# Two tiles of dense steps in flight at once, and turned one-hots made a stage earlier

### What does this kernel compute?

```python
hn = graph_norm(layernorm(x))                                  # per graph of 125 nodes
Q, K, V = (relu(segment_sum((hn @ W[etype])[src], dst) + b) for W, b in ...)   # 9 relations
score = exp(clip(sum(K[src] * Q[dst], -1) / sqrt(32), -10, 10))   # 8 heads
attn  = segment_sum(score * V[src], dst) / (segment_sum(score, dst) + 1e-6)
h2    = graph_norm(attn @ O_w + O_b)
x     = x + relu(h2 @ ffn1_w + ffn1_b) @ ffn2_w + ffn2_b
r     = layernorm(x)
mix   = softmax(r @ Wr + br)                                   # 8 experts
for e in range(8):                                             # three layers each
    y_e = relu(bn(relu(bn(r @ W1[e] + b1[e])) @ W2[e] + b2[e])) @ Wo[e] + bo[e]
out   = x + sum(mix[:, e] * y_e)
```

### Which lines change?

The dense steps of a tile are laid over 80 half blocks instead of 40: the normalizations, the attention's output product, the feed-forward and the router over the first 40 or so (NORMS), the 24 expert products over the next 37. While the messages of tile s run, the first part of tile s-1 and the experts of tile s-2 are laid between them, and each engine has its own list of half blocks (PE_AT, ACT_AT, DVE_AT, POOL_AT). Each of the two streams has its own semaphores and tiles of its own; the first has PSUM banks 6 and 7, the experts have banks 4 and 5, where before products took both pairs in turn, and an expert product now waits for each bank by itself and finishes one bank before it takes the other. The turned one-hots are compared out in the convolution, once per graph, stored to a table in HBM and loaded from there beside Q; the rows of node numbers for 128 partitions are no longer loaded in the third stage. After the last messages two bodies of dense steps remain. The diff, cut to its core:

```diff
+                lrow = t["lrow"].rearrange("(w e) -> w e", e=WIN)
+
+                def load_loc(graph, k):
+
+                    sp.dma_start(locb[k][:], lrow[bass.ds(graph * BPG, BPG), :].unsqueeze(1).broadcast_to([BPG, BN, WIN])
+                                 ).then_inc(loc_loaded[k], 16)
+
+                def store_graph(graph, k, more):
+
+                    sp.wait_ge(kv_ready, graph + 1 + C_RING)
+                    sp.dma_start(t["kv"][bass.ds(graph * GN, GN), :], kvo[k][:]).then_inc(stored, 16)
+                    sp.wait_ge(q_low, graph + 1)
+                    sp.sem_inc(sync_ticks)
+                    sp.dma_start(t["qt"][bass.ds(graph * GN, GN), :, :], qo[k][:]).then_inc(stored, 16)
+                    sp.wait_ge(turned_ready, graph + 1)
+                    sp.sem_inc(sync_ticks)
+                    sp.dma_start(t["hotT"][bass.ds(graph * GN, GN), :], turned[k][:]).then_inc(stored, 16)
+                    if more:
+                        load_loc(graph + 2, k)
+                    sp.wait_ge(stored, 48 * (graph + 1))
+                    sp.sem_inc(kvo_free)
+
...
+                def turn_hot(graph, g):
+
+                    v.wait_ge(loc_loaded[g % 2], 8 * (graph - g % 2 + 2))
+                    v.wait_ge(kvo_free, graph + 1)
+                    v.tensor_scalar(turned[g % 2][:], locb[g % 2][:], t["nid"][0:GN, :], None, ALU.is_equal
+                                    ).then_inc(turned_ready, 1)
...
                 def body(graph, g):
 
+                    turn_hot(graph, g)
...
-WHEN = {"attnT": 4, "o": 6, "up_0": 9, "up_1": 10, "down": 13, "rowsT": 16, "route": 18, "l1_0": 18, "l1_1": 19, "mixT": 20,
-        "l2_0": 21, "l1_2": 22, "l2_1": 23, "l3_0": 24, "bo_0": 24}
-for _n, _x in enumerate(CHAIN[6:]):
-    WHEN[_x] = 25 + _n * 14 // 18
-    if _n == 1:
-        WHEN["bo_1"] = WHEN[_x]
-PRODUCTS = list(WHEN)
...
+LAYERS = {x: HALVES + n * 37 // len(CHAIN) for n, x in enumerate(CHAIN)}
+PE_AT = {"attnT": 4, "o": 8, "up_0": 20, "up_1": 23, "down_0": 28, "down_1": 29, "rowsT": 35, "route": 39,
+         "mixT": 44, "bo_0": 45, "bo_1": 46, **LAYERS}
+ACT_AT = {"attnT": 5, "o": 9, "gn_std": 13, "gn_hi": 17, "up_0": 21, "up_1": 24, "ln_std": 32, "rowsT": 36, "mix_exp": 41,
+          "mixT": 45, **{x: n + 1 for x, n in LAYERS.items() if x[:2] != "l3"}}
+DVE_AT = {"attnT": 6, "g_stats": 10, "g_sums": 12, "g_scale": 14, "g_out": 16, "g_low": 18, "x_bias": 21, "x1": 30, "r_stats": 31,
+          "r_out": 33, "rowsT": 37, "logit": 40, "mix": 42, "mixT": 46, "bo_0": 47, "bo_1": 48,
+          **{x: n + 2 for x, n in LAYERS.items() if x[:2] == "l2"}, **{x: n + 1 for x, n in LAYERS.items() if x[:2] == "l3"}}
+POOL_AT = {"up_0": 22, "up_1": 25, **{x: n + 2 for x, n in LAYERS.items() if x[:2] == "l1"}}
...
-            locb = [sb(f"loc_rows{k}", [128, BPG * WIN], F16) for k in range(2)]
-            hotT = [sb(f"hot_nodeT{k}", [128, WIN], F16) for k in range(2)]
...
-        pair = [t["psum"][:, 4:6, :], t["psum"][:, 6:8, :], t["psum"][:, 0:1, :]]
-
-        PAIR = {"attnT": 0, "o": 1, "up_0": 0, "up_1": 1, "down": 0, "rowsT": 1, "route": 1, "mixT": 2, "bo_0": 2, "bo_1": 2}
-        for n, x in enumerate(CHAIN):
-            PAIR[x] = n % 2
+        norm_bank, expert_bank, mix_bank = t["psum"][:, 6:8, :], t["psum"][:, 4:6, :], t["psum"][:, 0, :]
+        bank_of = lambda p: norm_bank if p in NORMS else expert_bank if p in CHAIN else mix_bank
...
-            schedule(None, lambda b, h: edges_step(0, b, h), None, late)
-            with eng.Fori(0, NS - 2) as i:
-                schedule(i, lambda b, h: edges_step(i + 1, b, h), product, late)
-            schedule(NS - 2, lambda b, h: edges_step(NS - 1, b, h), product, late)
+            body(0, None, None)
+            body(1, 0, None)
+            with eng.Fori(0, NS - 3) as i:
+                body(i + 2, i + 1, i)
+            body(NS - 1, NS - 2, NS - 3)
             for b in range(2):
                 for half in range(2):
                     edges_step(NS, b, half)
-            schedule(NS - 1, None, product, late)
+            body(None, NS - 1, NS - 2)
+            body(None, None, NS - 1)
...
                         sp.sem_inc(ticks)
-                        sp.wait_ge(ht_ready, BPG * (graph - 1))
-                        sp.sem_inc(ticks)
-                    sp.dma_start(locb[k % 2][:], row(t["lrow"][bass.ds(graph * BPG * WIN, BPG * WIN)], 128)
-                                 ).then_inc(loc_loaded[k % 2], 16)
                     for part in range(2):
+                        sp.dma_start(hotT[k % 2][64 * part:64 * part + BN],
+                                     t["hotT"][bass.ds(graph * GN, GN), :].rearrange("(j p) e -> p j e", p=BN)
+                                     ).then_inc(q_loaded[k % 2], 16)
                         sp.dma_start(qw[k % 2][64 * part:64 * part + BN],
...
+                    with sp.Fori(0, NS - 3) as s:
+                        load_rows(s + 1)
+                        for k in range(2, TG):
+                            load_graph(s + 2, k)
+                        store_rows(s)
+                        for k in range(TG, TG + 2):
+                            load_graph(s + 2, k)
...
-                def turned_hot(s, b):
-
-                    n = BS * s + b
-                    graph = b // BPG
-                    if b % BPG == 0:
-                        v.wait_ge(loc_loaded[graph % 2], 16 * (TG // 2 * s + graph // 2 + 1))
-                    v.wait_ge(q_ready, n + 1)
-                    v.tensor_scalar(hotT[b % 2][:], locb[graph % 2][:, (b % BPG) * WIN:(b % BPG + 1) * WIN], t["nid"][:], None,
-                                    ALU.is_equal).then_inc(ht_ready, 1)
...
+                    def free(bank):
+
+                        if last is None:
+                            if bank == 0:
+                                st = DV.norms if p in NORMS else DV.experts
+                                e.wait_ge(st.sem, st.before(s))
+                        elif p not in CHAIN:
+                            if bank == 0 and last in TAKEN:
+                                wait(*TAKEN[last])
+                        elif last[:2] == "l3":
+                            wait(DV, f"{last}_add{bank}")
+                        else:
+                            wait(AC, f"{last}_{bank}")
+
                     if p == "attnT" or p == "rowsT":
...
+                        for mm in range(KC):
+                            free(mm)
+                            for k in range(KC):
                                 m = parts3(bk[:, mm, 0:TT], lambda pw: w(k, pw, m0 + mm), lambda pa: x(k, pa),
                                            k == 0, k == KC - 1)
```

More of the change, by code:

```diff
@@ L685, in conv_fast @@
         qo = [sb(f"qo{k}", [GN, 2, D], F16) for k in range(2)]
+        locb = [sb(f"loc_rows{k}", [GN, WIN], F16) for k in range(2)]
+        turned = [sb(f"turned_hot{k}", [GN, WIN], F16) for k in range(2)]
+        loc_loaded = [sem(f"loc_rows_loaded{k}") for k in range(2)]
+        turned_ready = sem("turned_hot_ready")
         q_low, sync_ticks = sem("q_low"), sem("sync_ticks")
@@ L716, in _ @@
                     sp.dma_start(bias[:, k * D:(k + 1) * D], row(a[f"{n}_bias"], GN)).then_inc(lb, 16)
-                with sp.Fori(0, NG // 2) as i:
-                    for g in range(2):
[L719 to L725, removed]
+                lrow = t["lrow"].rearrange("(w e) -> w e", e=WIN)
[15 more added lines that the diff above has]
+                    sp.sem_inc(kvo_free)
+                for k in range(2):
+                    load_loc(k, k)
+                with sp.Fori(0, NG // 2 - 1) as i:
+                    for g in range(2):
+                        store_graph(2 * i + g, g, True)
+                for graph in range(NG - 2, NG):
+                    store_graph(graph, graph % 2, False)
             @block.gpsimd
@@ L1191 @@
[L1191 to L1197, removed]
@@ new lines @@
+POOL_AT = {"up_0": 22, "up_1": 25, **{x: n + 2 for x, n in LAYERS.items() if x[:2] == "l1"}}
+in_order = lambda at: sorted(at, key=lambda x: at[x])
+NORMS = ("attnT", "o", "up_0", "up_1", "down_0", "down_1", "rowsT", "route", "gn_std", "gn_hi", "ln_std", "mix_exp", "g_stats",
+         "g_sums", "g_scale", "g_out", "g_low", "x_bias", "x1", "r_stats", "r_out", "logit", "mix")
+halves = lambda x, n: [f"{x}_{n}0", f"{x}_{n}1"]
+PE_OF = {x: [x] for x in in_order(PE_AT)}
+ACT_OF = {x: [f"{x}_0", f"{x}_1"] if x[:2] in ("up", "l1", "l2") else [x] for x in in_order(ACT_AT)}
@@ new lines @@
+ACT_OF.update({"attnT": ["attnT_hi"], "o": ["o_out"], "rowsT": ["rowsT_hi"], "mixT": ["mixT_hi"]})
+DVE_OF = {x: halves(x, "lo") if x[:2] == "l2" else halves(x, "add") if x[:2] == "l3" else [x] for x in in_order(DVE_AT)}
+DVE_OF.update({"attnT": ["attnT_lo"], "g_stats": ["gn_st"], "g_sums": ["gn_mv", "gn_a", "gn_b", "gn_c", "gn_d"],
+               "g_scale": ["gn_e", "gn_f", "gn_g", "gn_h"], "g_out": ["gn_out"], "g_low": ["gn_lo"],
```

(155 more changed lines are left out.)

207 lines of the change are left out of this document (108 added, 99 removed).

### What does the profiler show before the change?

How to read it: one execution, slowest core, us unless ns; L and a number is a source line. 1 busy time by engine, 2 the same in 40 slices (tenths; PEclk the granted TensorE clock), 3 DMA queues, 4 the chain that set the end, 5 groups by cost and what they waited for, 6 DMA issues and landing times.

```text
span 2982.9 us, 45866 instructions
## 1 busy us (share of the span) xinstructions
PE 2393.2 (80%) x15374; PEld 1772.5 (59%) x15374; DVE 1723.5 (58%) x3789; ACT 1016.1 (34%) x1975; POOL 1916.6 (64%) x1896
## 2 busy tenths in 40 slices
PE   4627998989998989636797969787888979797967
PEld 2316777777777777524565656565655656565644
DVE  3552333323333333267878787877878787878733
ACT  2441111111111111121453535354545445453625
POOL 3217777777777777357676767675766666676702
PEclk8658999999999999867898989998998989898979
DMA  7543444444444444467555455555564555556400
GB/s 176 168 131 112 121 120 121 120 121 120 120 121 120 121 120 121 126 206 229 155 155 167 135 177 146 166 151 170 148 181 134 165 153 155 162 150 182 115 14 8
DMA packets 173500, 416.19 MB, mean 140 GB/s; under 512 B 32182, under 2 KB 83828, under 8 KB 172904
## 3 DMA queue, kind: packets, MB, share of 16 engines
q0 software_dynamic: 107328, 321.62, 37.4%
q1 hardware_dynamic: 64566, 85.10, 9.0%
q10 hardware_dynamic: 1442, 7.33, 1.0%
HBM read 381.01 MB, written 32.88 MB: 139 GB/s over the span
## 4 chain that ended last, share of the span: by engine, by line
PE 33%; DVE 11%; issue 5%; DMA 3%; ACT 2%; POOL 2%; DVEq 0%; ACTq 0%; POOLq 0%
PE banks L1824 22%; PE banks L1808 9%; DMA kv_rows<-kv_table,kv_stage 3%; POOL kv_rows L1514 2%; DVE kv_rows L1633 2%; PE banks L1796 2%; DVE score_raw L1666 2%; DVE prod L1659 1%; DVE x_tile L1777 1%; DVE wide L1723 1%; ACT parts L1601 1%; DVE st L1695 1%; ACT wide L1600 1%; PE banks L1846 1%; DVE wide L1748 0%
## 5 line engine op out<-in xcount | busy, mean ns | idle before, releaser
L1514 POOL DMA_INDIRECT kv_rows<-kv_table,kv_stage x800 | 859.8, 1075 | 299.5 <-issue 215.2
L738 POOL DMA_INDIRECT rows<-hn_table,src_stage x800 | 757.8, 947 | 276.9 <-issue 239.1
L857 PE MATMUL banks<-w_parts,agg 128*125 128x384 f16 x4320 | 751.7, 332 | 0.0
L857 PEld LDWEIGHTS banks<-w_parts,agg 128*125 128x125 f16 x4320 | 585.8, 139 | 106.9
L1808 PE MATMUL banks<-kv_rows,hot_node 128*125 128x264 f32 x1600 | 451.0, 431 | 151.2 <-DVE kv_rows L1633 110.0
L1808 PEld LDWEIGHTS banks<-kv_rows,hot_node 128*125 128x125 f32 x1600 | 324.0, 210 | 236.5 <-issue 157.8
L795 DVE TENSOR_TENSOR agg<-banks,agg 128x450 f16<-128x450 f32 x200 | 125.3, 627 | 587.1 <-ACT agg L755 587.1
L1533 POOL TENSOR_TENSOR parts<-wide,parts 128x500 f16<-128x500 f32 x200 | 242.9, 1225 | 302.8 <-ACT parts L1601 301.9
L755 ACT ACTIVATE agg<-banks 128x450 f16<-128x450 f32 x200 | 111.7, 558 | 719.1 <-PE banks L843 715.2
L1600 ACT ACTIVATE wide<-banks,bn_bias,bn_scale 128x500 f32<-128x500 f32 x320 | 244.9, 765 | 228.8 <-PE banks L1824 224.4
L843 PE MATMUL banks<-hot,rows 128*128 128x108 f16 (+2 forms) x3200 | 215.8, 223 | 129.7 <-DMA rows<-hn_table,src_stage 129.4
(11 more groups left out here) (214 smaller groups left out, 2197.5 us busy)
## 6 DMA issues: line engine op xcount, KB each, us to landing
loc_rows<-node_in_window SPq DMA_DIRECT2D x40, 640.0 KB, 5.8
rows<-hn_table,src_stage POOLq DMA_INDIRECT x800, 3.7
kv_rows<-kv_table,kv_stage POOLq DMA_INDIRECT x800, 3.9
kv_table<-kvo SPq DMA_DIRECT2D x40, 250.0 KB
relation_weights<-res SPq DMA_DIRECT2D x12, 576.0 KB
weights_back<-relation_weights SPq DMA_DIRECT2D x9, 768.0 KB, 9.8
x_in<-in_x POOLq DMA_DIRECT2D x10, 500.0 KB, 14.9
hn_table<-hl SPq DMA_DIRECT2D x10, 500.0 KB
```

The costliest lines, as they stand in the source:

```text
L738: p.indirect_dma_start(out=rows[b % RING][:, k, :], out_offset=None, in_=t["tab"], in_offset=bass.IndirectOffsetOnAxis(ap=stage[q][:, col: ...
L857: m = e.matmul(cps[g % 2][h][0:GN, 0:HC], agg[g % 2][:, pa, kc, r, :], w[:, r, kc, pw, h * HC:(h + 1) * HC], start=(first == 0), stop=(fir ...
L1514: p.indirect_dma_start(out=kv[b % RK][:, k, :], out_offset=None, in_=t["kv"], in_offset=bass.IndirectOffsetOnAxis(ap=stage[h][:, col:col + ...
```

### How fast was the old version?

| | |
|---|---|
| time, median of 3 runs | 2986.58 us |
| the profiled execution, its own time | 2985.93 us |
| its span | 2982.9 us |
| busy over the span: PE, DVE, ACT, POOL | 80%, 58%, 34%, 64% |
| from 1700 to 2500 us (800 us): VectorE's compares for turned one-hots (L1618) | 53.3 us, 100 of 0.533 us |
| from 500 to 600 us (convolution): PE, DVE, POOL busy | 90.51, 31.33, 75.64 us of 100 |
| mean data rate, packets | 140 GB/s, 173500 |

### What was expected?

PE was taken to bound a full tile, some 125 us plus bank waits, 145. Sum: 1290 to the messages, 107 for tile 0, 118 for tile 1, 8 x 145 = 1160, drain 195: 2870 us, range 2785 to 2965.

### Did it help?

Slower: a run takes 3.6% more time than it did.

The change makes the kernel slower: 3093.3 us median of 5 runs (3076.77 to 3096.24) against 2986.58 (five runs by then, 2979.46 to 2987.98), a ratio of 1.0358 with a 95% interval of 1.0335 to 1.038. The profiled execution after is the quickest of the five (3076.77 us, span 3075.0), so the two traces differ by 92 us and the medians by 107.

A forecast was written before the change was run, and what follows sets the result against it.

The forecast's parts named there:

- Spreading the dense steps fills the half-idle normalization stretch: Inside a tile: PE, busy 10.69 of 20 us during normalizations, gets expert work from another tile to fill its waits.
- A full tile takes 145 us: Full tile of messages and dense steps: PE's some 125 us plus waits for expert bank copies, taken as 145 us.
- TensorE's own work, taken as some 125 us: PE in a full tile: about 24 expert products of 2.53 us, 15 us of norms, 20 times 2.2 us of messages.
- GpSimd's 107 us for 80 gathers: POOL in a full tile: 80 gathers at the messages-alone rate, 107 us; with 20 subtractions of 1.235 us, 132 us.
- The single bank pair holds TensorE up in a full tile: Expert products in a full tile: PE waits for the first half's two copies, 2 x 0.77 us, unless messages cover them.
- The drain takes 195 us with one pair and two bodies: After the last messages: two bodies without messages, about 4.2 us per product, 195 us where it was 145.
- The builds of turned one-hots are free in the convolution: Convolution: the builds moved there should cost nothing, as PE sets its pace.
- The strongest way to a slower kernel: In-order streams and single bank pair: full tile 163 us, drain 210, whole about 3030 us; chance of slower 0.08.

### Why was the prediction wrong?

The prediction was 2870 us, within 2785 to 2965, and faster with a chance of 0.89. Measured were 3093.3 us. The main cause of the slower kernel is the order of SyncE's program: the load of the next tile's first Q window and turned one-hots stands behind the wait for the last expert addition and the 500 KB output store, where the kernel before had it ahead of both. TensorE waited for it at seven tile ends, 98.5 us in all, and with that one load moved ahead the kernel took 2990.5 us, 0.9997 of the time before. The drain (the time after the last look-up) is the second: it grew by 92 us and used up what the messages had gained.

Even without the wait the time lies above the range, so the load alone does not account for the miss. In the trace of the changed kernel (3077 us) the distance to 2870 is made up of eight full tiles at 157.0 in place of 145 us (96), seven ends of tiles with the wait (some 76), and the drain of 239 in place of 195 us (44), less some 10 where the first tiles and the start came out otherwise.

- *Spreading the dense steps fills the half-idle normalization stretch.* Right in kind, wrong in worth. That stretch had TensorE busy 10.69 of 20 us, and in the middle of a tile it is now busy about 17 of 20. But the full stretches gave up nearly as much: with the load moved, stretches of 20 us within a tile hold 13.6 to 19.3 us of its work, where they held 10.7 to 20.0 before. Over whole tiles TensorE's share rose only from 83.6% (668.62 us of 800) to 86.3% (672.78 of 780, with the load moved), and a full tile took 157.0 us against 160.6 before.
- *A full tile takes 145 us.* This is the step that failed, in two parts. The first is a wait for a load that the sum left out: the diff shows the two loads behind the store of a tile whose experts now end at half block 36 of 40, with the look-up at 39. With it a tile took 167.9 us, without it 157.0. With the load put before the store but still behind the wait for the last addition, 5.5 of the 14.1 us per tile stayed, so the other 8.6 go with the store in front of it. The second part is TensorE's own work, taken as some 125 us. Its terms (24 products of 2.53 us, 15 for the normalizations, 20 times 2.2 for the messages) add up to 120 and take products at their best length, and the look-ups of Q, 63.2 us of busy time in 800, are in none of them. The trace before held the right number: 668.62 us busy in 800, which is 134 us for each tile of 160. Together with some 22 us of short waits that gives the 157.0. (GpSimd's 107 us for 80 gathers is 109 at the rate named, 22 in 30 us; nothing hangs on it.)
- *The single bank pair holds TensorE up in a full tile, for which 20 us were added (24 waits of 1.54 us would be 37).* Not there, but in the drain. With ScalarE's second copy left out for seven of eight experts a full tile still took 157 us; with a third of the matmuls of the experts' first two layers left out it took 144.0, 13.0 less. So TensorE's work sets a full tile, and a shorter hold of the banks gains nothing there.
- *The drain takes 195 us with one pair and two bodies, 4.2 us a product.* The mechanism was right: 3.9 to 4.3 us a product, and 105.2 us for the last body, which fell to 74.2 when its experts had two bank pairs. The size was off: from the last look-up to the end it was 239.3 us against 147.0 before. The first body without messages, normalizations of the last tile beside the experts of the one before, took 123 us, and the last store 11, where about 90 for both had been allowed.
- *The builds of turned one-hots are free in the convolution.* Nearly: TensorE was busy 634.7 us of 700 there after, 634.5 before, and the first look-up came 3.3 us later (3.9 to 7.4 in the traces of the six other kernels with the change).
- *The strongest way to a slower kernel, a wait behind nearly every product, 163 us a tile and 210 in the drain.* Its tile was near the 167.9 measured, but by luck, as its cause was another: in a full tile the lost time lay in one wait on a transfer.

With the load moved and the last tile's experts on two bank pairs the kernel took 2963.2 us, 0.9917 (0.9893 to 0.994) of the time before. Even then the layout returned little. From the first look-up to the last it took 88 us less than the kernel before (1457.8 against 1546.2), but 59 us came back after the last look-up (206 against 147), where one more body of dense steps has nothing beside it, and 7 ahead of the first. What makes up the 22 us of short waits in a full tile was not settled.

### What carries over to other kernels?

When a stage is laid over a longer pipeline, go through every transfer behind its last step, not only through the compute engines: a prefetch that shares an in-order queue with the output store inherits the store's wait and its transfer. Take an engine's floor from its busy time in the stretch, not from the best length of one instruction times the count. And count the pipeline's depth at the end: each further stage in flight adds a body that overlaps with no messages. There a second pair of PSUM banks was worth 31 us for one tile, while in a full tile a shorter hold of the banks was worth nothing.

### What did the runs show of the hardware?

- A store of 500 KB with 125 partitions outermost kept 3 tenths of the 16 DMA engines busy at some 106 GB/s, with nothing beside it. With 375 KB of loads queued behind it TensorE waited 14.1 us for them, and 5.5 us when the same loads were issued just ahead of it.
- Less work did not shorten a phase that was already waiting: with a third of the matmuls of two expert layers left out the drain took 237.6 us in place of 236.1. The granted clock in its last body was 0.80 where it had been 0.98, an unchanged product of 24 matmuls grew from 2.82 to 4.80 us, and 1.3 us of ScalarE's copies came onto the chain of each expert.
